# Zeroing the expert slots in stretches of eight rows instead of single rows

## The chip, the cores and the metric

The kernel runs on one core of a Trainium2 chip. The metric is the device time of one execution in microseconds, as the median of several runs. "The profile" is a page about one profiled execution, and "the trace" is what that page was made from. Engines are written as there: PE (TensorE), PEld (its weight loads), DVE (VectorE), ACT (ScalarE), POOL (GpSimd), and SP, which here only issues DMAs. A DMA's data are moved by 16 DMA engines that all queues share.

## What is computed

Four layers over x of 2048 tokens by 256 features, each with a residual and a layernorm in front:

```python
x = x + gnn0(layernorm(x), adj)      # inc = adj + mask / ||mask||; (inc @ x) / row sums of inc
x = x + ffn0(layernorm(x))           # 64 experts, top 2 of each token, plus a shared expert
x = x + gnn1(layernorm(x), adj, adj) # attention over the neighbours, gated
x = x + ffn1(layernorm(x))           # 8 experts, top 2, a layernorm of each expert's output
```

In `ffn0` the reference puts each token's row into a buffer of its expert, `buf = zeros(E, CAP, d).at[flat_e, pos].set(x_pairs)`, and works on the buffers. `adj` is 2048 x 2048 in float32, 16.8 MB.

## The kernel before

**First layer.** The adjacency matrix is handled as 16 column tiles of 128 x 2048 floats (1024 KB each). `load_adj` (L300) brings one tile into one of four buffers (`adj4`: two halves of `adj_buf` and two pieces of `w1_sb`, which the trace calls w_sb). For tile t, ACT makes the mask (`mask_adj`, L620 and L622), PE counts it (L1442), ACT takes the root (L614), DVE builds `inc_buf` (L913, L918), and PE multiplies it with the normalised rows (L1461, 16 matmuls). DVE then divides and adds the result to x (L933, L935), takes statistics (L927, L929), ACT takes the root of the variance (`sqrt_row`, L627), DVE normalises the row tile into `xio` (L944, L947), and PE transposes it (L1481) for the router.

**Order on ACT.** Everything on an engine runs in program order. In step t of the first layer ACT does, one after the other: `copy_T(t-2)` (L634, L636), `second_row(t-2)` (L642), `mask_adj(t+3)` (L620, L622), `sqrt_count(t+2)` (L614), `sqrt_row(t-1)` (L627). So a mask that waits for its adjacency tile also holds up the root of the row statistics behind it.

**The slots.** For ffn0 the normalised rows are scattered by POOL into the DRAM tensor `x0_dram` (L498), one region for each of 64 experts: S0 = 2144 rows of DX = 257 floats (1028 bytes). The expert stage later reads only the first M0 = 96 rows of each region, whether they were filled or not, so these 96 rows are zeroed first. This is `zero_rows(b)` (L317): one DMA for eight experts, 771.0 KB, from a zeroed piece of `rowsQ`. The second set of slots, `x1_dram`, is contiguous and is zeroed by `zero_piece` (L321) in pieces of 1028.0 KB, with 8224 bytes from each of 128 partitions.

**Order on SP.** SP issues every load and all zeroing. After the first four tiles and the constants it does, for each tile t whose `inc_buf` is ready (`inc_ready`), `load_adj(t+4)` and then:

```python
if c < 4:
    for b in range(3 * c, min(3 * c + 3, E0 // 8)):
        zero_rows(b)
    if c == 3:
        ...   # sw13, sw2, wgnn: three weight loads
else:
    zero_piece(t - 4)
```

So the eight `zero_rows` stand three, three and two behind the loads of tiles 4, 5 and 6, and the loads of tiles 5, 6 and 7 stand behind them. POOL waits for all eight (`x0_zeroed`) before its first scatter (`place_rows`, L498).

Of the kernel before, what the change touches and what calls it, by code (L numbers as in the profile page):

```python
# [21 lines left out]
E0, H0, CAP = 64, 128, 512  # L22
# [12 lines left out]
M0 = 96  # L35
# [4 lines left out]
DX = D + 1  # L40
# [39 lines left out]
def sweep(eng, step, first, lo, hi, last, per, chain=None, links=0):  # L80


    for t in range(first, lo):
        step(t, t, 0)
    turns = (hi - lo) // per
    with eng.Fori(0, turns) as i:
        if chain:
            chain.enter(i + 1, links)
        for c in range(lo, lo + per):
            step(per * i + c, c, i)  # L90
        if chain:
            chain.leave(turns + 1)
    for t in range(hi, last):
        step(t, t, 0)
# [7 lines left out]
def wait(eng, sem, value):  # L102

    if not isinstance(value, int) or value > 0:
        eng.wait_ge(sem, value)
# [14 lines left out]
def build(nc, x, adjb, gate, sw13, sw2, moe0, wgnn, wsaT, acol, wab, bab, bgcn, wg1, w1, w2, b1, b2, gamma, beta, out):  # L120
    ctx = ExitStack()
    with ctx:
# [3 lines left out]
        def sem(name):  # L126
            return ctx.enter_context(nc.semaphore(name))

        def dram(name, shape, dt=F32):
            return nc.dram_tensor(name, shape, dt, kind="Internal").ap()  # L130


        x0_dram = dram("x0_dram", (E0 * S0, DX))
# [94 lines left out]
        zeros = spare  # L228
# [40 lines left out]
        s = {n: sem(n) for n in names}  # L269
# [20 lines left out]
        x1_tiled = x1_dram.rearrange("(t p) d -> t p d", p=P)  # L290
        x1_pieces = x1_dram[0:E1 * N, :].rearrange("(b p r) d -> b p (r d)", p=P, r=8)
        FULL = 16 * TOPK * (NT // U)
        x0_tiled = x0_dram.rearrange("(e s) d -> e s d", e=E0)
        CONSTS = 8

# [2 lines left out]
        def _(sp):  # L298
# [15 lines left out]
                sp.dma_start(wm8[w], moe0[bass.ds(t, 1), :, :].rearrange("a p n -> (a p) n")).then_inc(wm_in[w], 16)  # L314

            def zero_rows(b):
                sp.dma_start(x0_tiled[8 * b:8 * b + 8, 0:M0, :].rearrange("e r d -> r e d"),  # L317
                             zeros[0:M0, 0:8 * DX].rearrange("p (e d) -> p e d", e=8)).then_inc(s["x0_zeroed"], 16)

            def zero_piece(b):  # L320
                sp.dma_start(x1_pieces[bass.ds(b, 1), :, :].rearrange("a p n -> (a p) n"), zeros[:, 0:8 * DX]).then_inc(s["x1_zeroed"], 16)  # L321
# [3 lines left out]
            def next_adj(t, c, i):  # L325
                sp.wait_ge(s["inc_ready"], t + 1)
                load_adj(t + 4, adj4[c % 4], adj4_in[c % 4])
# [4 lines that stand above are left out]
                        for dst, src in ((sw13_sb[:, :, :], sw13), (sw2_sb[:, :, :], sw2), (wc_sb[:, :, 0:2 * D], wgnn)):  # L332
                            sp.dma_start(dst, src).then_inc(s["late_in"], 16)
                else:
                    zero_piece(t - 4)
# [69 lines left out]
            for q in range(U):  # L405
                sp.wait_ge(rows_out[q], FULL + 16 * TOPK * (TA // U))
            for v in range(V):
# [14 lines left out]
            for q in range(U):  # L422
                sp.wait_ge(rows_out[q], 2 * FULL)
            sweep(sp, expert_loads1, NA - V, NA - V, NA - V + (T1 - NA) // V * V, T1 - V, V)
# [12 lines left out]
        def _(pool):  # L437
# [21 lines left out]
            def codes(t, c, layer=0):  # L459

                r = c % U
                if layer == 0 or c >= U:
                    wait(pool, rows_out[r], 8 * (t - r) + layer * FULL)
                pool.sem_inc(s["pool_passed"], 1)
# [421 lines left out]
        def _(dve):  # L886
# [341 lines left out]
            def normalise_row1(t, c):  # L1228
# [5 lines left out]
                if c >= U:  # L1234
                    dve.wait_ge(rows_out[r], 8 * (t - r) + FULL)
                dve.tensor_scalar(xio[:, 2 * r, 0:D], xs[:, bass.ds(t, 1), :].rearrange("p a d -> p (a d)"), mvl[:, half, 0:1], rsl[:, half:half + 1],
# [646 lines left out]
```

## Time and profile before

| | us |
|---|---|
| median of 3 runs (lowest to highest) | 702.26 (700.83 to 704.97) |
| the profiled execution | 698.42 |
| its span in the trace | 696.6 |
| PE busy | 645.0 (93%) |
| DVE busy | 488.4 (70%) |
| ACT busy | 333.4 (48%) |
| POOL busy | 333.8 (48%) |

PE is busy nearly everywhere, but a share of busy time is a mean over four layers. What a change in one stretch is worth is read there, from who waits for whom. Times in the rows below are microseconds from the start of the span unless they are marked ns.

### The profile page before, as it was taken

What the parts mean: (1) busy time and instruction counts of PE and PEld (TensorE: products, weight loads), DVE (VectorE), ACT (ScalarE), POOL (GpSimd) and SP (SyncE); (2) the same over time, 40 slices, a digit from 0 to 9 for tenths busy, and PEclk for the clock granted to TensorE, in tenths of its full rate; (3) what the DMA queues carried; (4) which work ended last, traced back from release to release, by engine and by line L of the source; (5) the groups of instructions that cost most, each with busy time, mean ns of one, the idle gap of its engine ahead of it and who ended that gap; (6) DMA issues with size and microseconds to landing.
All of it is one profiled execution on the core that took longest, in us unless ns stands there. A gap on an engine that the chain in (4) does not pass through costs nothing.

```text
span 696.6 us, 15249 instructions
## 1 busy us (share of the span) xinstructions
PE 645.0 (93%) x3993; PEld 565.8 (81%) x3994; DVE 488.4 (70%) x1334; ACT 333.4 (48%) x698; POOL 333.8 (48%) x514
## 2 busy tenths in 40 slices
PE   3998999999999999999999999999999998799960
PEld 3877888888899999877888888888888887688850
DVE  5777888876654555578488777767787654666678
ACT  5936555512233333237724443434344437587860
POOL 2005788885466556700000365554475525655550
PEclk9999999999999999999999999999999999999995
DMA  9999978992699999482082122322223015443257
GB/s 337 241 306 353 348 232 277 384 400 72 182 325 308 300 299 308 156 288 79 14 301 109 61 78 93 119 84 84 76 81 130 20 41 198 122 139 116 90 167 243
DMA packets 61021, 131.66 MB, mean 189 GB/s; under 512 B 9283, under 2 KB 39255, under 8 KB 54566
## 3 DMA queue, kind: packets, MB, share of 16 engines
q1 hardware_dynamic: 48694, 107.88, 46.8%
q0 software_dynamic: 8016, 16.83, 6.8%
q10 hardware_dynamic: 4256, 6.29, 2.6%
q8 instruction: 24, 0.39, 0.2%
q14 instruction: 31, 0.25, 0.1%
HBM read 88.76 MB, written 45.22 MB: 192 GB/s over the span
## 4 chain that ended last, share of the span: by engine, by line
PE 70%; DVE 12%; issue 4%; ACT 4%; DMA 4%; POOL 3%; SPq 2%; DVEq 0%; ACTq 0%; POOLq 0%
PE bank L1716 14%; PE bank L1711 13%; PE bank L1603 8%; PE bank L1461 7%; PE bank L1774 4%; PE bank L1622 4%; PE bank L1785 3%; PE bank L1597 3%; PE banks L1538 2%; DMA w_sb<-in_adjb 2%; PE bank L1674 2%; PE bank L1676 2%; DVE xs L1428 2%; DVE negs L1308 1%; PE bank L1538 1%
## 5 line engine op out<-in xcount | busy, mean ns | idle before, releaser
L473 POOL COPY mx<-mxr 128x2 f32 (+1 forms) x29 | 27.7, 955 | 216.4 <-DVE ixr L958 216.2
L1716 PE MATMUL bank<-rowsP,inc_buf 128*128 128x257 f32 x512 | 116.5, 380 | 0.0
L1711 PE MATMUL bank<-rowsQ,adj_buf 128*128 128x258 f32 x512 | 115.0, 382 | 0.0
L1461 PE MATMUL bank<-rowsP,inc_buf 128*128 128x257 f32 x480 | 110.6, 382 | 0.0
L1711 PEld LDWEIGHTS bank<-rowsQ,adj_buf 128*128 128x128 f32 x512 | 95.5, 189 | 14.0
L1716 PEld LDWEIGHTS bank<-rowsP,inc_buf 128*128 128x128 f32 x512 | 95.7, 189 | 13.6 <-issue 0.2
L1461 PEld LDWEIGHTS bank<-rowsP,inc_buf 128*128 128x128 f32 x480 | 88.7, 190 | 11.5
L498 POOL DMA_INDIRECT x_dram<-xio,slot x64 | 67.9, 1062 | 29.4 <-issue 22.2
L526 POOL DMA_INDIRECT pairs_dram<-slbc,idx_t x64 | 60.1, 940 | 40.9 <-DVE slbc L1106 26.6
L580 POOL DMA_INDIRECT pairs_dram<-slbc,idx_t x39 | 39.5, 1012 | 30.2 <-POOL idx_t L573 12.7
L784 ACT ACTIVATE negs<-negs 128x2048 f32<-128x2048 f32 x16 | 30.6, 1911 | 39.9 <-DVE negs L1308 39.9
L1097 DVE SCALAR_TENSOR_TENSOR av<-th,bank 128x96 f32<-128x96 f32 x64 | 16.2, 253 | 39.8 <-ACT th L699 39.8
L1774 PE MATMUL bank<-xT_t,wm 128*128 128x128 f32 x312 | 42.2, 278 | 0.7 <-ACT xT_t L839 0.5
L1774 PEld LDWEIGHTS bank<-xT_t,wm 128*128 128x128 f32 x312 | 37.9, 192 | 5.9 <-issue 1.7
L1315 DVE SCALAR_TENSOR_TENSOR inc_buf<-adj_buf,negs 128x2048 f32<-128x2048 f32 x16 | 36.6, 2287 | 3.4 <-ACT negs L784 3.0
L634 ACT ACTIVATE xT_t<-bank 128x256 f32<-128x256 f32 x46 | 17.5, 379 | 42.8 <-PE bank L1481 42.8
L1308 DVE SCALAR_TENSOR_TENSOR negs<-negs 128x2048 f32<-128x2048 f32 x16 | 36.7, 2292 | 0.6
L1306 DVE TENSOR_TENSOR negs<-slbc,rowsQ 128x2048 f32<-128x2048 f32 x16 | 36.5, 2282 | 0.1
L627 ACT ACTIVATE rsl<-mvl,eps_sb 128x1 f32<-128x1 f32 x32 | 9.4, 294 | 56.3 <-DVE mvl L929 56.3
L1785 PE MATMUL bank<-w_sb,g_t 128*128 x120 | 31.9, 388 | 3.4 <-DVE slbc L1399 3.1
L693 ACT ACTIVATE xT_t<-bank 128x192 f32<-128x192 f32 x64 | 21.1, 331 | 29.1 <-PE bank L1597 21.9
L1603 PE MATMUL bank<-xT_t,wm 128*128 128x96 f32 x256 | 33.8, 275 | 0.3 <-ACT xT_t L693 0.3
(256 smaller groups left out, 1390.1 us busy)
## 6 DMA issues: line engine op xcount, KB each, us to landing
adj_buf<-in_adjb SPq DMA_DIRECT2D x24, 1024.0 KB, 4.8
x_dram<-rowsQ SPq DMA_DIRECT2D x16, 1028.0 KB
wm<-in_moe SPq DMA_DIRECT2D x32, 384.0 KB, 3.9
w_sb<-in_moe SPq DMA_DIRECT2D x32, 384.0 KB, 5.2
w_sb<-in_adjb SPq DMA_DIRECT2D x8, 1024.0 KB, 9.3
x_dram<-rowsQ SPq DMA_DIRECT2D x8, 771.0 KB, 15.0
xio<-x_dram SPq DMA_DIRECT2D x64, 96.4 KB, 4.3
adj_buf<-x_dram SPq DMA_DIRECT2D x39, 128.5 KB, 2.1
```

The costliest lines, as they stand in the source:

```text
L498: pool.indirect_dma_start(out=(x0_dram, x1_dram)[layer], out_offset=bass.IndirectOffsetOnAxis(ap=slot4[:, r, k:k + 1], axis=0), in_=xio[:, ...
L526: pool.indirect_dma_start(out=pairs[0], out_offset=bass.IndirectOffsetOnAxis(ap=idx_t[0:M0, v, 0:1], axis=0), in_=y8[0:M0, v, :], in_offse ...
L580: pool.indirect_dma_start(out=pairs[1], out_offset=bass.IndirectOffsetOnAxis(ap=idx_t[:, v, 0:1], axis=0), in_=y8[:, v, :], in_offset=None ...
L1306: link(dve.tensor_tensor(v(negs[:, :]), slbc[:, bass.ds(t * P, P)].unsqueeze(1).to_broadcast([P, NT, P]), rowsQ[:, :, DA + 3:DA + 4].to_br ...
L1308: dve.scalar_tensor_tensor(out=negs[:, :], in0=negs[:, :], scalar=0.01, in1=negs[:, :], op0=ALU.mult, op1=ALU.min).then_inc(s["exponents_r ...
L1315: dve.scalar_tensor_tensor(out=inc_buf[:, half, :], in0=adj_buf[:, half, :], scalar=0.0, in1=negs[:, :], op0=ALU.not_equal, op1=ALU.mult). ...
L1461: last = pe.matmul(bank[2 + half][:, 0:D + 1], inc_buf[:, half, j * P:(j + 1) * P], rowsP[:, j, 0:D + 1], start=(j == 0), stop=(j == NT - 1))
L1603: last = pe.matmul(bank[2 + half][:, v * P:v * P + n], w[:, v * D + k * P:v * D + (k + 1) * P], xT_t[:, half, k, 0:n], start=(k == 0), sto ...
L1711: last = pe.matmul(bank[2 + half][:, 0:DA], adj_buf[:, half, j * P:(j + 1) * P], rowsQ[:, j, 0:DA], start=(j == 0), stop=(j == NT - 1))
L1716: last = pe.matmul(bank[half][:, 0:D + 1], inc_buf[:, half, j * P:(j + 1) * P], rowsP[:, j, 0:D + 1], start=(j == 0), stop=(j == NT - 1))
L1774: last = pe.matmul(bank[2 + half][:, c * P:(c + 1) * P], w1_t[:, half, k * H1 + c * P:k * H1 + (c + 1) * P], xT_t[:, half, k, :], start=(k ...
L1785: pe.matmul(y_banks[u][:, 0:D], g_t[:, half, k, :], w2_sb[:, bass.ds(e, 1), k * D:(k + 1) * D].rearrange("p a d -> p (a d)"), start=(k == ...
```

## The change

The same 96 rows of the same experts are set to zero from the same zeroed piece. The source, 96 partitions of 8 x 257 floats, is unchanged in size. Before, partition r wrote row r of each of eight experts, eight pieces of 1028 bytes. Now a partition writes eight rows that follow one another in one expert, one piece of 8224 bytes, and twelve partitions make up an expert.

```diff
         FULL = 16 * TOPK * (NT // U)
+        x0_blocks = x0_dram.rearrange("(e q r) d -> e q (r d)", e=E0, r=8)
         x0_tiled = x0_dram.rearrange("(e s) d -> e s d", e=E0)
...
             def zero_rows(b):
-                sp.dma_start(x0_tiled[8 * b:8 * b + 8, 0:M0, :].rearrange("e r d -> r e d"),
-                             zeros[0:M0, 0:8 * DX].rearrange("p (e d) -> p e d", e=8)).then_inc(s["x0_zeroed"], 16)
+                sp.dma_start(x0_blocks[8 * b:8 * b + 8, 0:M0 // 8, :], zeros[0:M0, 0:8 * DX]).then_inc(s["x0_zeroed"], 16)
```

No instruction is added, removed or moved on any engine; the lines behind the new one have a number one higher. What differs is the shape in which the eight DMAs walk their destination. On SP, before, from the load of tile 4 on (the numbers behind a name are the destination's shape as the instruction carries it, x_dram is `x0_dram`, rowsQ holds the zeros):

```order
L300 DMA adj_buf<-in_adjb 128x2048
L317 DMA x_dram<-rowsQ 96x8x257 x3
L300 DMA adj_buf<-in_adjb 128x2048
L317 DMA x_dram<-rowsQ 96x8x257 x3
L300 DMA w_sb<-in_adjb 128x2048
L317 DMA x_dram<-rowsQ 96x8x257 x2
L300 DMA w_sb<-in_adjb 128x2048
L333 DMA sw_sb<-in_sw 128x1024
```

and the same place on SP with the change:

```order
L301 DMA adj_buf<-in_adjb 128x2048
L318 DMA x_dram<-rowsQ 8x12x2056 x3
L301 DMA adj_buf<-in_adjb 128x2048
L318 DMA x_dram<-rowsQ 8x12x2056 x3
L301 DMA w_sb<-in_adjb 128x2048
L318 DMA x_dram<-rowsQ 8x12x2056 x2
L301 DMA w_sb<-in_adjb 128x2048
L333 DMA sw_sb<-in_sw 128x1024
```

Nothing has moved. Each zeroing DMA goes from 768 pieces of 257 floats with a first dimension of 96, to 96 pieces of 2056 floats with a first dimension of 8 (the experts) and a second of 12.

## Rows read from the trace of the kernel before

**Rows 1.** The page: span, busy time, DMA packets by size, HBM traffic.

```profile
span 696.6 us, 15249 instructions
PE 645.0 (93%) x3993; PEld 565.8 (81%) x3994; DVE 488.4 (70%) x1334; ACT 333.4 (48%) x698; POOL 333.8 (48%) x514
DMA packets 61021, 131.66 MB, mean 189 GB/s; under 512 B 9283, under 2 KB 39255, under 8 KB 54566
```

**Rows 2.** Waits from 35 to 80 us: who, for whom, total, times, longest.

```profile
ACT mask L620 <- DMA w_sb<-in_adjb: 6.5, 2, 3.5
...
POOL x_dram L498 <- DMA x_dram<-rowsQ: 3.5, 1, 3.5
```

**Rows 3.** ACT in order of time: start, duration, instruction, idle time before it.

```profile
52.02 1.91 ACT L620 ACTIVATE mask<-w_sb 128x2048 bf16<-128x2048 f32 x1 [3.48 <-DMA w_sb<-in_adjb]
...
55.94 0.28 ACT L627 ACTIVATE rsl<-mvl,eps_sb 128x1 f32<-128x1 f32 x1
...
61.55 1.91 ACT L620 ACTIVATE mask<-w_sb 128x2048 bf16<-128x2048 f32 x1 [3.03 <-DMA w_sb<-in_adjb]
...
65.46 0.28 ACT L627 ACTIVATE rsl<-mvl,eps_sb 128x1 f32<-128x1 f32 x1
...
68.03 1.91 ACT L620 ACTIVATE mask<-adj_buf 128x2048 bf16<-128x2048 f32 x1
```

**Rows 4.** PE in order of time, the three transposes behind those roots.

```profile
57.02 0.41 PE L1481 MATMUL bank<-ident,xio 128*128 128x128 f32 x2 [1.07 <-DVE xio L947]
...
66.54 0.41 PE L1481 MATMUL bank<-ident,xio 128*128 128x128 f32 x2 [0.68 <-DVE xio L947]
...
75.66 0.44 PE L1481 MATMUL bank<-ident,xio 128*128 128x128 f32 x2 [0.28 <-DVE xio L947]
```

**Rows 5.** SP's DMA issues in order of time: start, time to issue.

```profile
21.29 0.33 SPq L300 DMA_DIRECT2D adj_buf<-in_adjb  x1
21.66 3.41 SPq L317 DMA_DIRECT2D x_dram<-rowsQ  x3
...
35.62 5.63 SPq L300 DMA_DIRECT2D w_sb<-in_adjb  x1
41.30 4.04 SPq L317 DMA_DIRECT2D x_dram<-rowsQ  x2
45.38 4.72 SPq L300 DMA_DIRECT2D w_sb<-in_adjb  x1
```

**Rows 6.** Chain that ended last, 35 to 77 us: start, duration, what.

```profile
45.38 16.06 DMA w_sb<-in_adjb
...
61.55 1.92 ACT mask L620
```

**Rows 7.** Stretches: length, busy time by engine, PEclk, DMA share, GB/s.

```profile
28.00:35.50 7.50, 7.50 (x53) 6.72 (x51) 4.49 (x2) 6.79 (x6) 0.00 (x0) 1.00 1.09 251
40.50:47.50 7.00, 7.00 (x49) 6.16 (x48) 4.68 (x12) 3.65 (x4) 1.71 (x6) 1.00 1.12 232
52.50:57.50 5.00, 3.93 (x20) 3.14 (x20) 3.01 (x14) 3.69 (x4) 1.48 (x5) 1.00 1.12 227
```

**Rows 8.** Stretches between and after them, same columns.

```profile
48.00:51.00 3.00, 3.00 (x17) 2.52 (x17) 2.97 (x2) 0.54 (x2) 0.00 (x0) 1.00 0.99 376
...
134.00:144.00 10.00, 10.00 (x64) 8.76 (x63) 8.37 (x24) 1.83 (x6) 8.71 (x10) 1.00 1.02 413
132.00:135.00 3.00, 3.00 (x29) 2.75 (x26) 2.51 (x10) 1.62 (x3) 2.54 (x3) 1.00 1.06 427
76.00:119.00 43.00, 43.00 (x278) 37.58 (x278) 36.06 (x80) 25.66 (x35) 37.69 (x40) 1.00 0.79 270
```

**Rows 9.** DMAs issued from 20 to 62 us: times, size, median us to landing.

```profile
x_dram<-rowsQ SPq DMA_DIRECT2D x8, 771.0 KB, 15.0
adj_buf<-in_adjb SPq DMA_DIRECT2D x4, 1024.0 KB, 12.0
w_sb<-in_adjb SPq DMA_DIRECT2D x2, 1024.0 KB, 16.2
```

## The prediction

> **What bounds the kernel now.** I read the page first. PE is busy for 645.0 of 696.6 us [rows 1], so 51.6 us are all that everything else could give back, and the question is whether zeroing is in any of it. The list of waits from 35 to 80 us says yes, a little: ACT's mask waits twice for a tile of the adjacency matrix, 6.5 us together, and POOL waits once, 3.5 us, for the zeroed slots [rows 2]. ACT in order of time places them: before the masks of tiles 6 and 7, 3.48 and 3.03 us [rows 3]. The mask of tile 8 has no wait.
>
> What such a wait costs is read one engine on. Behind each mask stands the root of the row statistics (L627, 55.94 and 65.46 us) [rows 3]; DVE normalises with it, and PE's transposes wait for DVE: 1.07, 0.68 and 0.28 us [rows 4]. That is 2.03 us of idle PE, all that these waits cost now. The chain of work that ended last goes the same way: 16.06 us of transfer of tile 7, then the mask at 61.55 us [rows 6]. From 76 to 119 us PE is busy for 43.00 of 43.00 us [rows 8]. So from tile 7 on there is nothing left that would absorb a delay: if tile 7 lands later by x, the mask, the root, the transposes and everything behind them come later by x.
>
> Then why tile 7 is late. SP issues tile 6 at 35.62 us and tile 7 at 45.38 us [rows 5], while a tile takes about 2.5 us to move at the 413 GB/s of a stretch in which the DMA engines are full (1.049 MB / 413) [rows 8]. They land 16.2 us after issue in the median [rows 9]. They stand in line: while zeroing moves, the traffic is 251, 232 and 227 GB/s with a DMA share above 1 [rows 7], and between two such stretches, while tiles move, it is 376 [rows 8]. The DMA engines are full in both and the zeroing DMAs use them badly. **From 21 to 61 us the first layer is bound by the DMA engines, and its end is when tile 7 lands.**
>
> **The change, priced.** Instructions, bytes and order are the same. Two things differ in each of the eight DMAs: 96 pieces instead of 768, and a first dimension of 8 instead of 96.
>
> Cost of zeroing now: 771.0 KB [rows 9] is 0.7895 MB; at 251, 232 and 227 GB/s [rows 7] that is 3.15, 3.40 and 3.48 us a DMA, and with three, three and two of them 9.4 + 10.2 + 7.0 = 26.6 us ahead of tile 7.
>
> Cost of a large piece: the trace has the same piece, 8224 bytes, in the zeroing of the second set of slots. It fills part of the 134 to 144 us stretch at 413 GB/s, and the best 3 us show 427 [rows 8]. That is 25.8 to 26.7 GB/s for each of 16 DMA engines. Why the small pieces are slow I need not know.
>
> The Trainium skill, DMA: Bandwidth & Descriptors, section Specifications, puts the smallest transfer for full rate at 512 bytes. By that rule the 1028 byte pieces would be at full rate now, and longer ones would buy nothing. The trace disagrees (232 against 413 GB/s).
>
> How many DMA engines share one zeroing DMA is the open price, and it decides the sign. Every bulk DMA in the rows has a first dimension of 96 or 128 on both sides, so that 16 divides it; none has 8. The bounds are:
>
> - 16 share it: 0.7895 MB / 413 = 1.91 us each, 15.3 us for eight, 11.3 us less than now.
> - 8 share it, one for each expert: 98.7 KB for each at 25.8 GB/s is 3.82 us, 30.6 us for eight, **4.0 us more** than now. At 26.7 GB/s it is 3.70 us, 29.6 us, 3.0 us more. The other eight DMA engines would be idle for most of that, and they cannot help, since a tile has landed only when its slowest share has.
>
> I take the second. The 96 pieces come as 8 groups of 12, and only the first dimension of a destination looks like what is dealt out; in the old shape it was 96. Between 3.0 and 4.0, nearer the long stretch than the best 3 us, I take **+3.7 us** for the landing of tile 7.
>
> The Trainium skill, same page, section Why a DMA increments its semaphore by 16 and not by 1, states the rule: the number of engines is the largest up to 16 that divides the slowest dimension of both sides. For 8 and 96 it gives 8. It speaks against this change, and by it the sum is the second bound; no run here has shown it yet.
>
> What this does on the way. Tile 5 would be about 3 x (3.8 - 3.15) = 2 us later and tile 6 about 6 x 3.8 - 19.6 = 3.2 us later, so the first wait of 3.48 us becomes near 6.7. PE's gap behind it grows by about as much. Tile 7 adds the last 0.5. The two ACT waits do not add up; the second contains the first, because the queue of transfers, not the engines, sets both. POOL's first scatter waits for the eighth zeroing, about as much later as tile 7, so its lateness lies beside that of PE and adds nothing. For tile 8 the margin is thin: behind tile 7 come 1.3 MB of weights (3.2 us) and the tile itself (2.5 us), so it lands near 71; its mask runs at 68.03 us now [rows 3] and would run near 71.7. Up to there it is free.
>
> SP's own time falls: it spends 3.41 and 4.04 us on issuing these DMAs, and 5.63 and 4.72 us on the two tile loads stuck behind them [rows 5]. That is worth nothing. The queue of data, not the issue, decides when a tile lands.
>
> The sum: profiled execution 698.42 + 3.7 = 702.1. The runs' median is 3.84 us above the profiled execution, so on the median 702.26 + 3.7 = **706.0 us**.
>
> **Rivals.**
>
> *A. Eight shares, as forecast*, +3.0 to +4.5 us: 705.3 to 706.8. For it: the shape. Against it: no row with such a shape. Chance 0.65.
>
> *B. Sixteen shares after all, faster.* If the 96 pieces are dealt out however they are grouped, eight DMAs cost 15.3 us. Tile 6 then lands some 8 us before its 52.02 and tile 7 some 11 us before its 61.5, both before ACT asks (48.5 and 58.5). The waits of 3.48 and 3.03 us go, and with them PE's 2.03 us [rows 4], but no more, since PE is then the bound. 702.26 - 2.03 = 700.2 us. It decides as soon as a zeroing DMA costs less than 3.33 us. Chance 0.15.
>
> *C. Eight shares, but hidden.* With half the DMA engines idle each of the others may run faster; at 29.7 GB/s the eight DMAs cost 26.6 us, as now, and the time is 702.3. For it only that 413 is a rate of all 16 together, against it that nothing in the rows goes above 427. Chance 0.10.
>
> *D. Eight shares, and more is late.* Tile 8 misses its thin margin, or the writes are slow by their destination and not their size. At the old rate for each engine (232 / 16 = 14.5 GB/s) a DMA would cost 6.8 us and the whole 28 us more, 730; at something between, 708 to 715. Chance 0.10.
>
> **How the numbers follow.** What a measurement of this kernel can tell from no change is about 0.5%, 3.5 us. A reaches from below to above this bound, a little more of it above: 0.38 slower, 0.27 the same. B and C are the same but for 0.03 of faster, D is slower: slower 0.48, same 0.49, faster 0.03. The likeliest single time is 706.0, A's own range with the spread of the runs 704.5 to 708. The range must reach B, or 0.25 would be left out below: 700.0 to 708.5 leaves out D and little else.
>
> **What would show it.** If right: in the stretches where zeroing moves, the traffic falls to about 207 GB/s or, beside a tile's other half, somewhat above, with a DMA share near one half instead of above 1; the waits of L620 grow from 6.5 us to some 13; PE's gaps from 57 us on grow from 2.03 to near 6; POOL's wait of 3.5 us grows to about 7; after 80 us everything is shifted by the same 3.7. Packets fall by 5376 (6144 to 768) from 61021 [rows 1], and SP issues tiles 6 and 7 in about 0.4 us each. If B is right, the DMA share stays near 1 at about 400 GB/s and L620 never waits. What would make the forecast wrong is the number of shares above all, then the rate of one engine when its neighbours are idle.

## The result and the profile after

In the first set the changed kernel took 703.48 us (median of 21 runs, 700.82 to 705.42) against 701.28 us for the kernel before (21 runs, 699.38 to 704.97): ratio **1.0025, 95% interval 1.0013 to 1.0036**, which is 1.75 us slower (the ratio is taken over all runs; the two medians differ by 2.20). The forecast was 3.7 us slower. Its direction and its range held, its size was about twice the measured one. Three more sets of the same two kernels, told below, gave 1.0055, 1.0038 and 1.0056.

The profiled execution after took 704.27 us. The page (answers to [rows 1]):

```profile
span 702.5 us, 15249 instructions
PE 647.9 (92%) x3993; PEld 568.2 (81%) x3994; DVE 488.9 (70%) x1334; ACT 333.1 (47%) x698; POOL 334.0 (48%) x514
DMA packets 55581, 131.66 MB, mean 187 GB/s; under 512 B 9219, under 2 KB 33047, under 8 KB 48358
```

There are 5440 packets fewer, about the 5376 expected, for the same bytes. The waits from 35 to 80 us (answer to [rows 2]):

```profile
ACT mask L620 <- DMA w_sb<-in_adjb: 10.2, 2, 6.7
POOL x_dram L498 <- DMA x_dram<-rowsQ: 7.1, 1, 7.1
...
PE bank L1481 <- DVE xio L947: 5.8, 2, 4.2
```

ACT in order of time (answer to [rows 3]):

```profile
55.30 1.91 ACT L620 ACTIVATE mask<-w_sb 128x2048 bf16<-128x2048 f32 x1 [6.66 <-DMA w_sb<-in_adjb]
...
65.56 1.91 ACT L620 ACTIVATE mask<-w_sb 128x2048 bf16<-128x2048 f32 x1 [3.53 <-DMA w_sb<-in_adjb]
...
73.41 1.91 ACT L620 ACTIVATE mask<-adj_buf 128x2048 bf16<-128x2048 f32 x1 [0.61 <-DMA adj_buf<-in_adjb]
```

The mask of tile 6 starts 3.3 us later than before, that of tile 7 4.0 us later. PE from 60 us on (answer to [rows 4]):

```profile
60.28 0.66 PE L1481 MATMUL bank<-ident,xio 128*128 128x128 f32 x2 [4.24 <-DVE xio L947]
60.74 5.89 PE L1461 MATMUL bank<-rowsP,inc_buf 128*128 128x257 f32 x16
...
71.42 0.38 PE L1481 MATMUL bank<-ident,xio 128*128 128x128 f32 x2
71.64 3.64 PE L1461 MATMUL bank<-rowsP,inc_buf 128*128 128x257 f32 x16
```

The gap at 57 us has grown from 1.07 to 4.24 us, and there is none at 71 us although ACT waited 3.53 us for tile 7. The reason stands in the second row: 16 matmuls take 5.89 us where the same group takes 3.64 further down. The chain that ended last, from 20 to 90 us, says the same. It runs over the transfer of tile 6, and not of tile 7 as before, and from 60.28 us on over PE alone:

```profile
35.72 19.56 DMA w_sb<-in_adjb
```

Stretches of the same trace (length, busy time of PE, PEld, DVE, ACT, POOL, then PEclk, DMA share, GB/s; the first three answer [rows 7], the fourth lies nearly all inside the first, the last begins inside PE's gap):

```profile
28.00:35.50 7.50, 7.50 (x55) 6.72 (x53) 4.39 (x2) 6.88 (x6) 0.00 (x0) 1.00 0.71 280
40.50:47.50 7.00, 7.00 (x49) 6.17 (x48) 4.82 (x11) 4.17 (x4) 1.66 (x6) 1.00 0.75 291
52.50:57.50 5.00, 3.54 (x16) 2.76 (x15) 1.90 (x11) 2.17 (x2) 1.49 (x5) 1.00 0.88 337
...
33.00:36.00 3.00, 3.00 (x23) 2.69 (x21) 2.93 (x4) 1.95 (x2) 0.00 (x0) 1.00 0.54 208
...
58.50:65.30 6.80, 5.01 (x13) 4.12 (x14) 5.63 (x6) 1.96 (x6) 1.33 (x1) 0.50 0.63 248
```

The DMA share fell from 1.09, 1.12, 1.12 to 0.71, 0.75, 0.88: part of the 16 DMA engines stand idle while tile 6 is waited for. The traffic is nevertheless higher than before. I read this as the other part having run ahead into the tiles; the views give only the mean over the 16. From 33 to 36 us it is 208 GB/s at a share of 0.54, close to what eight DMA engines alone were priced at. And from 58.5 to 65.3 us TensorE's clock was granted at half (1.2 instead of 2.4 GHz). PE stood idle from 56.0 to 60.3 us, so the clock fell inside the gap and stayed low for 5 us of work behind it. SP's issues (answer to [rows 5]):

```profile
35.72 0.34 SPq L301 DMA_DIRECT2D w_sb<-in_adjb  x1
36.10 1.38 SPq L318 DMA_DIRECT2D x_dram<-rowsQ  x2
43.14 0.34 SPq L301 DMA_DIRECT2D w_sb<-in_adjb  x1
```

The loads of tiles 6 and 7 are issued in 0.34 us each instead of 5.63 and 4.72, tile 7 2.2 us sooner, and land later all the same.

The expert stage begins with the first L1603 on PE, the place at which to read what the first layer cost. Before, then after:

```profile
180.41 1.13 PE L1603 MATMUL bank<-xT_t,wm 128*128 128x96 f32 x8 [0.26 <-ACT xT_t L693]
```

```profile
184.73 1.13 PE L1603 MATMUL bank<-xT_t,wm 128*128 128x96 f32 x8 [0.25 <-ACT xT_t L693]
```

In four profiles of each it was 180.4, 181.0, 181.3 and 180.6 us before, and 184.7, 185.0, 184.9 and 185.0 us after. **The first layer became 4.1 us longer.**

### The profile page after: what moved, and what is told of

It is laid out like the page before. It is cut to its first block, busy times and chain, and to the rows that moved or that the text cites. A ratio compares the mean times of both kernels' runs of the same rounds, so it can differ in the third digit from the quotient of the medians.

```text
span 702.5 us, 15249 instructions
## 1 busy us (share of the span) xinstructions
PE 647.9 (92%) x3993; PEld 568.2 (81%) x3994; DVE 488.9 (70%) x1334; ACT 333.1 (47%) x698; POOL 334.0 (48%) x514
## 4 chain that ended last, share of the span: by engine, by line
PE 72%; DVE 11%; issue 5%; DMA 4%; ACT 4%; POOL 3%; ACTq 0%; DVEq 0%; SPq 0%; POOLq 0%
PE bank L1716 14%; PE bank L1711 13%; PE bank L1461 9%; PE bank L1603 8%; PE bank L1774 4%; PE bank L1622 4%; PE bank L1785 3%; DMA w_sb<-in_adjb 3%; PE bank L1597 3%; PE banks L1538 2%; PE bank L1674 2%; PE bank L1676 2%; DVE xs L1428 1%; PE bank L1481 1%; PE banks L1491 1%
## 5 line engine op out<-in xcount | busy, mean ns | idle before, releaser
L526 POOL DMA_INDIRECT pairs_dram<-slbc,idx_t x64 | 60.1, 939 | 41.0 <-DVE slbc L1106 26.6
L1603 PE MATMUL bank<-xT_t,wm 128*128 128x96 f32 x256 | 33.9, 275 | 0.3 <-ACT xT_t L693 0.3
```

Source lines behind the costliest of these rows:

```text
L526: pool.indirect_dma_start(out=pairs[0], out_offset=bass.IndirectOffsetOnAxis(ap=idx_t[0:M0, v, 0:1], axis=0), in_=y8[0:M0, v, :], in_offse ...
L1603: last = pe.matmul(bank[2 + half][:, v * P:v * P + n], w[:, v * D + k * P:v * D + (k + 1) * P], xT_t[:, half, k, 0:n], start=(k == 0), sto ...
```

## Experiments

All are compared with the kernel before, run in the same set. Interval in brackets.

### How many DMA engines share a zeroing DMA

**Large pieces on 16.**

```diff
-                sp.dma_start(x0_blocks[8 * b:8 * b + 8, 0:M0 // 8, :], zeros[0:M0, 0:8 * DX])
+                e, q = 16 * (b // 2), 6 * (b % 2)
+                sp.dma_start(x0_blocks[e:e + 16, q:q + 6, :], zeros[0:M0, 0:8 * DX])
```

> The same eight zeroing DMAs with 8224 byte pieces, but each over 16 experts and 6 stretches (destination 16x6x2056). Theory (the first dimension sets how many of the 16 DMA engines share a DMA): zeroing costs 1.9 us a DMA, L620 never waits for tile 6 or 7, PE's gaps at 57, 66 and 75 us go, DMA share near 1 at about 400 GB/s while zeroing moves; 2 us below before, ratio about 0.997 (0.995 to 0.999). Rival (a zeroing DMA of large pieces is slow for another reason, such as HBM writes at this stride): 1.0025 like the change.

Measured 697.43 us, ratio 0.9974 [0.9962, 0.9986]. Three stretches of its trace, and its only wait of a mask for a tile (at 49.22 us, tile 6):

```profile
28.00:35.50 7.50, 7.50 (x55) 6.72 (x52) 4.42 (x2) 6.85 (x6) 0.00 (x0) 1.00 1.00 334
40.50:47.50 7.00, 7.00 (x49) 6.16 (x48) 4.69 (x11) 3.72 (x4) 1.71 (x6) 1.00 1.00 353
52.50:57.50 5.00, 5.00 (x25) 4.34 (x25) 3.70 (x14) 2.17 (x7) 2.20 (x5) 1.00 0.94 315
```

```profile
49.22 1.91 ACT L621 ACTIVATE mask<-w_sb 128x2048 bf16<-128x2048 f32 x1 [0.61 <-DMA w_sb<-in_adjb]
```

The DMA share is back at 1.00, 1.00 and 0.94, and only the way the same pieces are grouped has changed. So the count of the destination's first dimension decides (the source's is 96 in both), as the rule of the Trainium skill says that the prediction named (DMA: Bandwidth & Descriptors, section Why a DMA increments its semaphore by 16 and not by 1). The expert stage begins at 178.3 us, 2.5 us before the mean of the kernel before (180.8). Rival B's gain of 2.03 us was about right. Its price was not: tile 6 was ready 2.8 us sooner than before, which makes a zeroing DMA (19.65 - 2.8) / 6 = 2.8 us, not 1.9.

> Large pieces on 16 shares, a second time, in the company of the changed kernel. Theory: 0.997 to 0.998 of before again, so 5 to 6 us below the changed kernel, all of it in the waits for tiles 6 and 7. Rival (the first 0.9974 was a chance of the clock): within 0.1% of before.

697.19 us, ratio 0.9949 [0.9930, 0.9968]; in that set the changed kernel took 703.67 us. **This version beats both kernels**, by little: the gain over the kernel before is 0.26 to 0.5% by the set, that over the changed one 0.9% in this set.

**Large pieces on 12.**

```diff
-                sp.dma_start(x0_blocks[8 * b:8 * b + 8, 0:M0 // 8, :], zeros[0:M0, 0:8 * DX])
+                sp.dma_start(x0_blocks[8 * b:8 * b + 8, 0:M0 // 8, :].rearrange("e q n -> q e n"), zeros[0:M0, 0:8 * DX])
```

> The same DMAs with 8224 byte pieces, stretches outermost (destination 12x8x2056). Theory (shares): 12 DMA engines share one, 2.55 us a DMA, 20.4 us for eight against 26.6 before and about 30 with the change; L620 waits for neither tile, ratio about 0.997 to 0.998, as with 16. Rival (only a split over 16 or a power of two works, 12 falls back to 4 or 8): waits of L620 as with the change or longer, ratio 1.0025 or above.

698.45 us, ratio 0.9988 [0.9973, 1.0004], which can't be told from the kernel before. It lies between 8 and 16, but short of the expected gain: DMA shares 0.86 and 0.89, and still 4.64 us of wait for tile 6 and 1.24 us for tile 7. The order 8, 12, 16 holds. The price for 12 (2.55 us) was too low, as for 16: the masks of tiles 6 and 7 start at 53.21 and 60.94 us, which makes a zeroing DMA 3.5 and 3.2 us. This run writes the same regions as the change, DMA by DMA, and differs from it only in which dimension stands first.

### Is it the length of the pieces or the number of shares

**Short pieces on 8**: each DMA takes every second row of eight experts, 48 rows each, and there are 16 DMAs (the lines that these replace, and POOL's wait for sixteen DMAs instead of eight, are not shown).

```diff
+                for odd in range(2):
+                    sp.dma_start(x0_tiled[8 * b:8 * b + 8, 0:M0, :].rearrange("e (r two) d -> two e r d", two=2)[odd],
+                                 zeros[0:M0, 0:4 * DX]).then_inc(s["x0_zeroed"], 16)
```

> Pieces of 1028 bytes again, but first dimension 8: sixteen DMAs with destination 8x48x257 instead of eight with 96x8x257, the same rows zeroed. Theory (number of shares and length of a piece are two separate prices): with 8 shares a piece of 1028 bytes costs each DMA engine as little as the 47 ns of the first ones or as much as the 90 ns of the later ones, so 789.5 KB take 4.5 to 8.6 us, 36 to 69 us for all against 26.6 before: 10 to 40 us slower, ratio 1.013 to 1.06. Rival (length of the piece does not matter, shares alone do): 30.6 us, as with the change, ratio about 1.005.

711.53 us, ratio 1.0178 [1.0148, 1.0207] (two runs). The mask of tile 7:

```profile
73.68 1.91 ACT L621 ACTIVATE mask<-w_sb 128x2048 bf16<-128x2048 f32 x1 [5.83 <-DMA w_sb<-in_adjb]
```

That is 11.7 us later than the 62.0 us which the four profiles of the kernel before show on average, so 789.5 KB cost (26.6 + 11.7) / 8 = 4.8 us on 8 shares in short pieces, against 3.8 in long ones. Length and shares are two prices: the change gained on the first and lost more on the second.

**Short pieces on 16, each share inside one expert** (the same with 16 experts and 24 rows of each).

> Pieces of 1028 bytes on a first dimension of 16: sixteen DMAs with destination 16x24x257, each share inside one expert, the same rows zeroed. With 8 such shares tile 7 was ready 11.6 us later than before, that is 4.8 us for 789.5 KB or 20.7 GB/s for each DMA engine, while before 16 engines got 14.8 each. Theory A (the rows of one partition, spread over eight experts, made the old DMAs slow): 16 x 20.7 = 330 GB/s, 2.4 us for 789.5 KB, no waits of L620 for tiles 6 and 7, ratio 0.997 as with large pieces on 16. Theory B (16 engines writing short pieces have a common limit near 235 GB/s): 3.3 us, waits of L620 as before, ratio 1.000 (0.999 to 1.001).

702.02 us, ratio 1.0021 [1.0006, 1.0036]. Its stretches, as above:

```profile
28.00:35.50 7.50, 7.50 (x57) 6.75 (x55) 4.21 (x2) 7.07 (x6) 0.00 (x0) 1.00 1.13 228
40.50:47.50 7.00, 7.00 (x48) 6.13 (x47) 4.90 (x11) 4.28 (x4) 1.58 (x6) 1.00 1.11 221
```

Theory A falls: a share that stays in one expert is no faster. Theory B, a common limit, is nearer, but its range (0.999 to 1.001) was missed too: this run is slower than the kernel before, and its mask of tile 7 starts at 64.06 us, 2.1 us later.

The 221 to 251 GB/s that 16 DMA engines reach with 1028 byte pieces are a mean over a fall. In the kernel before the first zeroing DMAs move 348 GB/s from 27 to 29 us, twice the 171 of eight DMA engines in the run above, and from 31 to 34 us only 194. Here it is 333 and 200. On eight it stays: 171 and 163. The later groups of the kernel before start fast and slow down in the same way, behind each tile anew (342 GB/s from 51 to 52 us, 204 from 53 to 55). So on 16 the price of a short piece is no constant. What limits 16 of them after the first few us was not tried.

### Does the fall of the clock belong to the loss

**The change with 56 extra matmuls in PE's gap.**

```diff
                 wait(pe, s["xT_ready"], t - 1)
+                if c == 2:
+                    for j in range(56):
+                        pe.matmul(bank[4][:, 2 * P:3 * P], ones_b[:, :], ones_b[:, :], start=True, stop=True)
                 transposes(t, c % 2, xio[:, 2 * (c % U), 0:D])
```

> The change with 56 extra 128x128 bf16 matmuls (about 4.1 us, results unused) on PE just ahead of the transposes that wait 4.24 us at 56 us. Theory (part of the loss is the fall of TensorE's clock to 0.5 that follows this gap from 58.5 to 65.3 us in the profiled execution): no fall there, the 16 matmuls behind it take 3.64 us and not 5.89, PE's steps from 70 us on stand about 2 us earlier; ratio to before about 1.000 to 1.001, instead of 1.0025. Rival (the clock costs nothing, the landing of tile 7 sets the end): ratio stays 1.0025 or goes up by what the extra matmuls push.

703.44 us, ratio 1.0068 [1.0049, 1.0088]. The clock did not fall, and the time did not either, so the theory is refuted. Its PE, the transposes of three steps in a row:

```profile
60.17 0.44 PE L1481 MATMUL bank<-ident,xio 128*128 128x128 f32 x2 [1.12 <-DVE xio L947]
70.77 0.41 PE L1481 MATMUL bank<-ident,xio 128*128 128x128 f32 x2 [1.73 <-DVE xio L947]
79.82 0.44 PE L1481 MATMUL bank<-ident,xio 128*128 128x128 f32 x2 [0.20 <-DVE xio L947]
```

At full clock PE is ready sooner and then waits 1.73 us for what tile 7 holds up; from there on it stands within 0.3 us of the changed kernel, and the chain that ended last now runs over the transfer of tile 7. To rule out that the matmuls cost something by themselves, both ran in one set:

> The changed kernel, unchanged, beside the one with the extra matmuls on one chip. Both profiles have every step from 88 us on at the same place (88.80 and 88.71), so theory (the landing of tile 7 sets the end, the fall of the clock behind the gap is hidden under the next wait): the two take the same time, some 0.5 to 0.7% above before, and the 1.0025 of the first comparison belongs to that set of runs. Rival (the extra matmuls themselves cost about 3 us in runs without the profiler): this one stays at 1.0025 and the other at 1.0068.

> The change with the 56 extra matmuls once more, on the same chip as the change alone. Theory: same time as the change alone, within 1 us. Rival: about 3 us above it, 1.007 against 1.0025.

703.50 us, 1.0055 [1.0035, 1.0075], for the change alone, 703.37 us, 1.0063 [1.0045, 1.0080], with the matmuls. The same.

**Tile 7 ahead of the last two zeroing DMAs**, without and with the extra matmuls.

```diff
-                    for b in range(3 * c, min(3 * c + 3, E0 // 8)):
+                    for b in ((0, 1, 2), (3, 4, 5), (), (6, 7))[c]:
```

> The change with the load of tile 7 ahead of the last two zeroing DMAs instead of behind them. Tile 7 lands some 7 us earlier, so L620 no longer waits for it. Theory (in the changed kernel PE runs without a gap from 60 us on, at half clock for 6.8 us, and that hides the wait for tile 7): steps of PE stand as with the change (71.4, 80.1, 88.8 us), same time as the change. Rival (the landing of tile 7 sets the end, as forecast): steps from 70 us on are 0.5 to 2 us earlier and the time falls by as much.

> Tile 7 ahead of the last two zeroing DMAs, and the 56 extra matmuls ahead of the transposes at 56 us, so that neither the wait for tile 7 nor the fall of the clock is there. Theory (each of the two hides the other): steps of PE at about 69, 78 and 86.5 us, 2 us ahead of the change and of either alone, ratio to before 0.003 below that of the change. Rival (only one of them matters): no better than the better of the two alone.

1.0049 [1.0030, 1.0068] and 1.0050 [1.0036, 1.0063]. In the first the mask of tile 7 started at 61.52 us without a wait. PE's steps stood 0.9 us before those of the change and the expert stage began at 183.8 us, 1.1 us earlier, which is the rival's forecast; its fall of the clock was 3.4 us and not 6.8. The ratio does not show this gain. In the second PE's steps began as the theory has it, 2.5 us ahead of the change, and lost 1.1 us of that by the next:

```profile
68.94 0.38 PE L1481 MATMUL bank<-ident,xio 128*128 128x128 f32 x2
...
78.64 0.38 PE L1481 MATMUL bank<-ident,xio 128*128 128x128 f32 x2
```

```profile
73.54 1.91 ACT L620 ACTIVATE mask<-adj_buf 128x2048 bf16<-128x2048 f32 x1 [3.22 <-DMA adj_buf<-in_adjb]
```

Tile 8 now stood behind the zeroing and was late. The expert stage began at 183.4 us, 1.5 us before that of the change, but the forecast ratio, 0.003 below that of the change, did not come. So the wait for tile 7 and the fall of the clock do hide each other, but with both gone a third wait takes part of their place. While the DMA engines are the bound, moving a load mostly chooses which tile is late.

### Why the sets differ

> The kernel before, unchanged, as a second sample: its profiled execution was 698.42 us, below all of its 21 timed runs (699.38 to 704.97, median 701.28). Theory: the timed runs differ from the profiled one by falls of TensorE's clock that the profiled one escaped before 677 us; then the runs fall into groups by their mean granted clock, the highest clock (0.986) near 698.5 to 700 us, lower ones (0.980 to 0.984) at 701 to 703 us. Rival: the runs differ by something else, and clock and time are not tied. Ratio to before 1.000 in both.

> The changed kernel for a third time. Two comparisons gave 1.0025 and 1.0055, with the same median for it (703.48, 703.50) and two for the kernel before (701.28, 699.06). Theory (the loss is 4 us, by the landing of tile 7; the first set had a kernel before with more falls of the clock in its last layer): the ratio comes out at 1.005 to 1.0065, and at equal mean clock of the last layer the two kernels are 4 us apart. Rival (the loss is near 2 us and the second set was off): 1.002 to 1.003.

> The kernel before, unchanged, for its profile beside its times. The changed kernel had the same median in three sets (703.48, 703.50, 703.67), the one with large pieces on 16 in two (697.43, 697.19), while the kernel before had 701.28, 699.25, 699.06 and 700.37. Theory (short pieces written by 16 DMA engines have a common limit that differs from chip to chip): where the median of the kernel before is above 700, its mask of tile 7 starts later than the 61.6 to 62.1 us of the two profiles at hand, and where it is below 699.5 it starts there. Rival (its last layer differs): the mask of tile 7 starts at 61.6 to 62.1 us whatever the median.

> The kernel before once more. Its profiles so far start the expert stage (first L1603) at 180.4, 181.0 and 181.3 us, its sets have medians of 701.28, 699.25, 699.06, 700.37 and 699.60. Theory (the small pieces are written at a rate that differs by chip and run): a set with a median above 700 shows a profile whose expert stage starts later than 181.3 us. Rival: it starts at 181 us whatever the median.

> The changed kernel beside it. Its profiles start the expert stage at 184.7, 185.0 and 184.9 us. Theory: again 184.9, and a median of 703.5 to 703.7 as in the three sets before, whatever the kernel before does, so that the ratio is set by the latter: 1.0055 where that has 699.3, 1.003 where it has 701.3. Rival: both move together, and the ratio is the same in every set.

The kernel before against itself gave 0.9998 [0.9984, 1.0012], 0.9989 [0.9977, 1.0002] and 0.9999 [0.9985, 1.0013] in these three repetitions (first, third and fourth of the five expectations above). The theory of the second, 1.005 to 1.0065, was missed with 1.0038; so was its rival, 1.002 to 1.003. The two kernels, set by set:

| set | before, us (runs) | changed, us (runs) | ratio [interval] |
|---|---|---|---|
| first | 701.28 (21) | 703.48 (21) | 1.0025 [1.0013, 1.0036] |
| second | 699.06 (11) | 703.50 (6) | 1.0055 [1.0035, 1.0075] |
| third | 700.37 (23) | 703.67 (12) | 1.0038 [1.0025, 1.0051] |
| fourth | 699.22 (16) | 703.20 (6) | 1.0056 [1.0039, 1.0074] |

The changed kernel moves by 0.5 us, the one before by 2.2. The ratio is set by the latter. The forecast of the last expectation (703.5 to 703.7) missed by 0.3, its point held. Whether the small pieces do it stays **open**: the sets of the three repeated profiles of the kernel before had medians of 699.25, 699.60 and 699.22 us, none above 700, so no trace of the kernel before from a set in which it was slow is at hand. Two things on record narrow it. In the third set it is slower at the same mean clock: 700.64 us in the ten runs with 0.985, against 699.48 in the nine of the first repetition's set, so there the clock is not the cause. And the only trace of short pieces on 16 from that set, the one with 16x24x257, begins the expert stage at 182.9 us, later than all four of the kernel before. That fits the small pieces, but its layout differs too.

One source of scatter within a set is shown. In the last layer the clock falls in some executions and not in others. From 600 to 615 us the changed kernel, and then the fourth profile of it:

```profile
600.00:615.00 15.00, 12.13 (x79) 9.84 (x78) 9.74 (x47) 7.93 (x24) 9.07 (x16) 0.89 0.49 132
```

```profile
600.00:615.00 15.00, 12.13 (x87) 10.38 (x86) 10.56 (x50) 9.19 (x27) 9.39 (x16) 1.00 0.47 122
```

Their spans are 702.5 and 700.7 us at nearly the same start of the expert stage (184.7 and 185.0). In the set of the first repetition the kernel before took 696.7 to 698.7 us in the runs with a mean clock of 0.987 and 698.7 to 700.6 us in those with 0.985. Of eight profiles of the two kernels, three of the changed one and one of the one before show this fall. Four profiles of each can't tell whether the change makes it more frequent. Of the pair read above, only the changed one shows it. Their spans differ by 5.9 us, of which 4.3 are there when the expert stage begins; the other 1.6 come later, where the fall is.

## Why the prediction missed

- **What bounds the first layer**: right that it is the queue of transfers, wrong in the path. The forecast had tile 7's landing set the end, with tile 6's wait contained in it. Tile 7's mask came 4.0 us later (3.5 over four profiles), the expert stage 4.3 (4.1). But in the changed kernel the chain ran over tile 6, PE's gap of 4.24 us and the matmuls at half clock, and PE did not wait for tile 7 at all; in one of its four profiles it ran over tile 7. With the clock kept up tile 7 did set the end, at the same place within 0.3 us. That the two paths are equally long is luck.
- **Shares**: right. Eight, with a DMA at (19.65 + 3.28) / 6 = 3.8 us from tile 6, as priced (19.65 us is the old cost of six).
- **The way there**: the first wait was forecast near 6.7 us and was 6.66; POOL's about 7 and was 7.1; ACT's two together some 13 and were 10.2. The 13 was a slip: by the working itself it is 6.5 + 3.7 = 10.2. PE's idle time was forecast near 6; it was 4.24, with 2.25 us more in a group of matmuls at half clock. That fall was not foreseen. Tile 8's margin was too thin by 0.61 us; it is no firm number, since two of the other profiles of the kernel before show waits of 0.51 and 1.20 us there.
- **The DMA share** was to fall to one half and the traffic to 207 GB/s. Over the whole stretches it fell to 0.71, with 280: the tiles' halves on the idle DMA engines run in the same stretch, which I allowed for with "somewhat above" and undersized. From 33 to 36 us both were as forecast, 0.54 and 208.
- **Rival B** was the wrong price for 16 shares (1.9 against 2.8 us) with the right gain, since PE's idle time capped it.
- **The step that failed is the last one, the sum.** I added 3.7 us from one trace to a median of three runs, 702.26. That median itself was 701.28 with 21 runs, and in this set the change added 1.75 us, not 3.7. The term was mis-sized by 2 for that comparison and by 0 to 1 for the others (3.8, 2.7 and 3.9 us by their ratios). The runs show that it is the kernel before that was slower in the first set; they do not show why. I had taken for granted that a kernel whose DMA engines are full loses the same in every set. I gave "the same" 0.49 and "slower" 0.48, and the measured 0.25% is within the half per cent that I called the same.

## What to carry to other kernels

Before making a DMA's pieces longer, look at the first dimension on both sides of the new shape: 96 pieces in 8 groups went over half of the DMA engines, in 16 groups over all, and a ratio of 1.0025 to 1.0056 became 0.995 to 0.997. Judge a transfer in a full queue by when the last load behind it lands, not by its own rate or its issue time, and expect the next load to be late when one is moved ahead. A difference of half a per cent between two profiles is worth reading place by place, since 1.6 us of it can be a fall of the clock in a layer that the change never touched.

## What the runs showed of the hardware

- Writing 1028 byte pieces to DRAM, 16 DMA engines together moved 221 to 251 GB/s over the stretches read here, but 348 in the first 2 us and 194 some 4 us later; 8 of them moved 163 to 171 throughout.
- With 8224 byte pieces 8 moved 207 (789.5 KB in 3.8 us) and 16 about 280 (in 2.8 us), both worked out from the start of tile 6's mask, where zeroing from 128 partitions beside weight loads runs at 413. The last gap is unexplained.
- PE stood idle from 56.0 to 60.3 us; its clock was granted at half from 58.5 to 65.3 us, and 16 matmuls took 5.89 instead of 3.64 us. Taking the fall away gained nothing (703.37 against 703.50 us), since the wait for tile 7 then came to light.
